# A graph transformer kernel: an edge sort cut into fifteen pieces and spread over the work around it

## The diff under test

VectorE's sort becomes a set of functions called at fifteen places: stages 1 to 15 ahead of the table preparation, the next 21 in its wait for TensorE, then pieces that alternate between columns (across partitions) and lines (within rows). TensorE's transposes of the keys are placed between tiles of the passes, in the same program order as the tiles, and ScalarE's copies with them. Keys and values come ahead of the queries; the keys' exponentials run among the queries' tiles and the queries' among those of h0. The attention's weights load, and are turned, ahead of the table preparation; x loads behind the edge lists' round trip through DRAM. The flags are made between the statistics and the normalisation of x. The loops of the three passes are unrolled.

```diff
@@ sync: order of loads
-            sp.wait_ge(S("x_cleared"), 1)
-            load(X[:, 0:T - 1, :], ..., "ld_x")
-            load(X[0:TAIL, T - 1, :], ..., "ld_x")
             sp.wait_ge(S("packed"), 1)
...
             load_prep(MAIN, 0)
-            store_slots(MAIN, 0)
-            sp.wait_ge(S("sorted"), 1)
-            sp.dma_start(pk["f"]..., srtV).then_inc(S("pkf_st"), 16)
-            sp.wait_ge(S("prep_done"), 1)
-            for i, (w, n) in enumerate((("L0_mix_Wq", 2), ("L0_mix_Wkv", 4), ("L0_mix_Wproj", 2))):
-                load(wraw[:, o:o + n, :], ..., "ld_wraw")
+            sp.wait_ge(S("x_cleared"), 1)
+            load(X[:, 0:T - 1, :], ..., "ld_x")
+            load(X[0:TAIL, T - 1, :], ..., "ld_x")
             layer_weights(0)
+            for i, (w, n) in enumerate((("L0_mix_Wq", 2), ("L0_mix_Wkv", 4), ("L0_mix_Wproj", 2))):
+                load(wraw[:, o:o + n, :], ..., "ld_wraw")
+            store_slots(MAIN, 0)
...
                 if g == 0:
+                    sp.wait_ge(S("sorted"), 1)
+                    sp.dma_start(pk["f"]..., srtV).then_inc(S("pkf_st"), 16)
                     sp.wait_ge(S("pkf_st"), 16)
@@ vector: the pieces
-            sort_edges()
+            def key_turn_out(at_, k):
+                L(ts(keys[1 - at_][:, :], keys[at_][:, :], signs[:, 8 + k:9 + k], None, ALU.mult))
+                tell("keys_out")
+            def key_columns(k):
+                v.wait_ge(S("keys_in"), 2 * k + 1)
+                key_merge(1 - turned_keys()[2 * k], 2 << k)
+                tell("keys_out")
+            def key_lines(k):
+                v.wait_ge(S("keys_in"), 2 * k + 2)
+                at_ = key_merge(1 - turned_keys()[2 * k + 1], SC)
+                if k < 6:
+                    key_turn_out(at_, k + 1)
+                else:
+                    L(v.tensor_copy(srtV, keys[at_][:, :]))
+                    tell("sorted")
+            keys_at = key_rows(key_signs(), 1, 5)
@@ vector: the order
-            consts_of(MAIN, 0)
-            flags_of(MAIN, 0)
+            consts_of(MAIN, 0, more_rows)      # key_turn_out(key_rows(keys_at, 6, 8), 0)
             v.wait_ge(S("ld_x"), 32)
+            norm_stats()
+            key_columns(0)
             score_weights(0, *GATS[0])
+            flags_of(MAIN, 0)
             norm(0, nodes(R2))
-            v.wait_ge(S("q_copied"), 1)
-            elu1(R4[:, 0:2 * T * P], "q")
+            key_lines(0)
+            for k in range(1, 5):
+                key_columns(k)
+                key_lines(k)
+            key_columns(5)
             v.wait_ge(S("kv_copied"), 1)
             elu1(R1[:, 0:T * C], "k")
             L(v.memset(V0[:, :, :, 128:129], 1.0))
             tell("k_ready")
+            key_lines(5)
             v.wait_ge(S("ctx_ps"), 1)
...
             tell("ctx_ready")
+            key_columns(6)
+            v.wait_ge(S("q_copied"), 1)
+            elu1(R4[:, 0:2 * T * P], "q")
+            tell("q_ready")
+            key_lines(6)
             v.wait_ge(S("h_copied"), 1)
             split_scores(0, *GATS[0])
@@ scalar
+            def after_kv(t):
+                if t % 3 == 1:
+                    key_copy(3 + t // 3)
+            def after_q(t):
+                if t == 4:
+                    key_copy(11)
+                if t % TB == TB - 1:
+                    elu_exp(t // TB)
+            def after_h0(t):
+                if t == 4:
+                    key_copy(13)
+                if t % TB == TB - 1 and t < T - 1:
+                    elu_exp(4 + t // TB)
             consume(s, "wT", ...)
             tell("wT_ready")
+            key_copy(0)
             node_std(0)
+            key_copy(1)
             to_xt(0)
+            key_copy(2)
+            consume(s, "kv", kv, after_kv)
             tell("kv_copied")
+            consume(s, "q", ..., after_q)
+            tell("q_copied")
+            key_copy(12)
+            consume(s, "h0", ..., after_h0)
+            tell("h_copied")
@@ tensor
-            turn_keys()
-            prepare(MAIN, 0)
             pe.wait_ge(S("ld_wraw"), 48)
             fill(pe, "wT", w_turn)
+            pe.wait_ge(S("wT_ready"), 1)
+            prepare(MAIN, 0)
+            turn_keys(0)
+            turn_keys(1)
             x_turn("xT0", nodes(R2), 1, "norm_block")
             pe.wait_ge(S("xt_ready"), 1)
-            fill(pe, "q", q_rows)
-            product("kv", ..., 512)
+            turn_keys(2)
+            product("kv", ..., 512, lambda t: turn_keys(3 + t // 3) if t % 3 == 1 else None)
+            fill(pe, "q", q_rows, lambda t: turn_keys(11) if t == 4 else None)
+            turn_keys(12)
             pe.wait_ge(S("k_ready"), 1)
             context(K0, ...)
             pe.wait_ge(S("ctx_ready"), 1)
-            product("h0", ..., C + 16)
+            product("h0", ..., C + 16, lambda t: turn_keys(13) if t == 4 else None)
+            pe.wait_ge(S("q_ready"), 1)
             fill(pe, "mixo", mixo)
```

More of the change, by code:

```diff
@@ L91, in _passes @@
         if g == 0:
-            out += [("q", 2 * TB * 2), ("kv", T), ]
+            out += [("kv", T), ("q", 2 * TB * 2)]
         out.append((f"h{g}", T))
@@ L254, in build @@
         SC = FFN.edges // P
-        srtV = R4[:, 6400:6400 + SC].bitcast(I32)
+        srtV = R3[:, 8448:8448 + SC].bitcast(I32)
         srtT = R4[:, 6400 + SC:6400 + 2 * SC].bitcast(I32)
@@ L289, in build @@
         tileI = R1[:, 6420:6420 + MAIN.slots // 2].bitcast(I32)
-        wraw = R1[:, 0:2048].rearrange("p (o c) -> p o c", o=8)
+        wraw = R4[:, 0:2048].rearrange("p (o c) -> p o c", o=8)
         wT = R3[:, 6400:8448].rearrange("p (k o m) -> p k o m", k=2, o=8)
@@ L390, in loop, with consume @@
                 self.n = n0 + per * count
-        def consume(eng, name, fn):
+        def consume(eng, name, fn, after=None):
             base, n = BASE[name]
-            if n == T:
+            if n == T and not after:
                 with eng.Fori(0, T // TB) as i:
@@ L404, in consume, with fill @@
                     fn(t, t % TB).then_inc(S("bank_free"), 1)
+                    if after:
+                        after(t)
             eng.wait_ge(S("bank_free"), base + n)
-        def fill(eng, name, fn):
+        def fill(eng, name, fn, after=None):
             base, n = BASE[name]
@@ L425, in _ @@
             load(srtV, A["L0_ffn_edge_index"][1].rearrange("(p c) -> p c", p=P), "ld_fedges")
-            sp.wait_ge(S("x_cleared"), 1)
-            load(X[:, 0:T - 1, :], A["x"][0:(T - 1) * P, :].rearrange("(t p) c -> p t c", p=P), "ld_x")
-            load(X[0:TAIL, T - 1, :], A["x"][(T - 1) * P:N, :], "ld_x")
             sp.wait_ge(S("packed"), 1)
@@ L487, in _ @@
             load_prep(MAIN, 0)
-            store_slots(MAIN, 0)
-            sp.wait_ge(S("sorted"), 1)
-            sp.dma_start(pk["f"][0:FFN.edges].rearrange("(p c) -> p c", p=P), srtV).then_inc(S("pkf_st"), 16)
-            sp.wait_ge(S("prep_done"), 1)
-            for i, (w, n) in enumerate((("L0_mix_Wq", 2), ("L0_mix_Wkv", 4), ("L0_mix_Wproj", 2))):
-                o = (0, 2, 6)[i]
-                load(wraw[:, o:o + n, :], A[w].rearrange("(o p) c -> p o c", p=P), "ld_wraw")
             def flat(name):
@@ L515, in layer_weights @@
                     load(att_row(g, q), flat(wnames[g][q + 1]).unsqueeze(0).to_broadcast((P, c)), "ld_gw")
+            sp.wait_ge(S("x_cleared"), 1)
+            load(X[:, 0:T - 1, :], A["x"][0:(T - 1) * P, :].rearrange("(t p) c -> p t c", p=P), "ld_x")
+            load(X[0:TAIL, T - 1, :], A["x"][(T - 1) * P:N, :], "ld_x")
             layer_weights(0)
+            for i, (w, n) in enumerate((("L0_mix_Wq", 2), ("L0_mix_Wkv", 4), ("L0_mix_Wproj", 2))):
+                o = (0, 2, 6)[i]
+                load(wraw[:, o:o + n, :], A[w].rearrange("(o p) c -> p o c", p=P), "ld_wraw")
+            store_slots(MAIN, 0)
             row(2, "L0_gnn_b2", "ld_b")
@@ L545, in _ @@
                 if g == 0:
+                    sp.wait_ge(S("sorted"), 1)
+                    sp.dma_start(pk["f"][0:FFN.edges].rearrange("(p c) -> p c", p=P), srtV).then_inc(S("pkf_st"), 16)
                     sp.wait_ge(S("pkf_st"), 16)
@@ L700, in _, with key_stage, key_halves, key_merge @@
             L(tt(srtV, srtV, srtT, ALU.bitwise_or))
-            def sort_edges():
+            def key_stage(lo, hi, lo_x, hi_x, to):
+                B = lo.shape[-1] * 2
+                y = keys[to].rearrange("p (n b) -> p n b", b=B)
+                L.all([tt(y[:, :, 0:B // 2], lo, hi_x, ALU.min), tt(y[:, :, B // 2:B], lo_x, hi, ALU.max)])
+            def key_halves(x, B):
+                x = x.rearrange("p (n b) -> p n b", b=B)
+                return x[:, :, 0:B // 2], x[:, :, B // 2:B]
+            def key_merge(at_, B):
+                while B > 1:
+                    lo, hi = key_halves(keys[at_][:, :], B)
+                    key_stage(lo, hi, lo, hi, 1 - at_)
+                    at_, B = 1 - at_, B // 2
+                return at_
+            def key_signs():
```

(79 more changed lines are left out.)

## The program it belongs to

```python
edge_index = jnp.stack([src, dst])          # 50000 edges
xn = _layernorm(x, axis=-1)
x = x + _L0_gnn_ref(xn, edge_index, ...) + _L0_mix_ref(xn[None], Wq, Wkv, Wproj, bproj)[0]
x = x + _L0_ffn_ref(..., L0_ffn_edge_index)[0]   # 32768 edges, unsorted, GAT over 2048 nodes

def _L0_mix_ref(x, Wq, Wkv, Wproj, bproj):       # 8 heads of 32 channels
    q = einsum('bnc,oc->bno', x, Wq);  k, v = einsum('bnc,oc->bno', x, Wkv)   # split in heads
    q = jax.nn.elu(q) + 1.0
    k = jax.nn.elu(k) + 1.0
    D_inv = 1.0 / maximum(einsum('bhnd,bhd->bhn', q, k.sum(axis=2)), 1e-06)
    context = einsum('bhnd,bhne->bhde', k, v)
    attn = einsum('bhnd,bhde->bhne', q, context) * D_inv[..., None]
    return einsum('bnc,oc->bno', attn, Wproj) + bproj
```

## Baseline

| | before |
|---|---|
| median of 3 runs | 3651.5 us (3650.37 to 3656.62) |
| the profiled execution's own time | 3648.48 us |
| its span | 3645.6 us |
| TensorE busy | 2368.3 us (65%) |
| VectorE busy | 1975.4 us (54%) |
| GpSimd busy | 1650.8 us (45%) |
| ScalarE busy | 870.1 us (24%) |
| mean granted TensorE clock | 0.759 of full speed |

### Its profile

One profiled execution on the slowest core, in us unless ns is written; L12 is line 12 of the kernel. 1 busy time (PEld: TensorE's weight loads), 2 busy tenths in 40 slices (PEclk: granted clock), 3 DMA queues, 4 the chain that ended last, 5 costly groups with the idle time before them and its releaser, 6 DMA issues.

```text
span 3645.6 us, 44307 instructions
## 1 busy us (share of the span) xinstructions
PE 2368.3 (65%) x11309; PEld 1743.2 (48%) x11310; DVE 1975.4 (54%) x5111; ACT 870.1 (24%) x2269; POOL 1650.8 (45%) x1673
## 2 busy tenths in 40 slices
PE   1287367677765677775466669996567777753394
PEld 0146244454543455554455557874445554443262
DVE  6523567777764454547344442226757777786332
ACT  0042021121133555554112122221111211110020
POOL 0000547777707777770677710000177777710202
PEclk9798578888787888886555569998777787786555
DMA  1301334444414444440111120000244444402133
GB/s 49 113 14 58 93 86 132 127 127 131 121 63 125 136 129 135 129 129 14 42 36 35 30 66 0 0 0 0 71 127 125 126 131 125 131 20 47 54 103 111
DMA packets 148929, 299.89 MB, mean 82 GB/s; under 512 B 35878, under 2 KB 90585, under 8 KB 148595
## 3 DMA queue, kind: packets, MB, share of 16 engines
q0 software_dynamic: 75360, 188.47, 19.7%
q1 hardware_dynamic: 73492, 110.50, 9.6%
HBM read 266.41 MB, written 32.44 MB: 82 GB/s over the span
## 4 chain that ended last, share of the span: by engine, by line
PE 33%; POOL 26%; DVE 17%; issue 13%; DMA 5%; ACT 3%; DVEq 1%; SPq 1%; POOLq 0%; ACTq 0%; PEldq 0%
POOL arena L633 25%; PE PS L1843 9%; PE PS L1944 5%; PE PS L1954 5%; DMA arena<-tab,idx 3%; PE PS L1750 3%; PE PS L1684 2%; PE PS L2032 2%; DVE keys L718 2%; PE PS L2026 2%; DVE arena L999 1%; PE PS L1771 1%; DVE arena L1018 1%; DVE MA L681 1%; PE PS L1903 1%
## 5 line engine op out<-in xcount | busy, mean ns | idle before, releaser
L633 POOL DMA_INDIRECT arena<-tab,idx x1608 | 1595.6, 992 | 1605.4 <-issue 845.7
L1843 PE MATMUL PS<-arena,oneh 128*128 128x272 f32 (+1 forms) x3216 | 1041.6, 485 | 222.9 <-DVE arena L999 147.4
L1843 PEld LDWEIGHTS PS<-arena,oneh 128*128 128x128 f32 x3216 | 744.1, 260 | 458.7 <-DVE arena L999 207.6
L1018 DVE TENSOR_TENSOR arena<-arena,PS 128x272 f32 (+1 forms) x804 | 314.3, 391 | 182.7 <-PE PS L1843 89.9
L999 DVE TENSOR_TENSOR arena<-arena 128x512 f32<-128x512 f32 (+1 forms) x584 | 306.9, 567 | 29.5 <-DVE MB L681 10.7
L1419 ACT ACTIVATE oneh<-PS 128x1024 f32<-128x1024 bf16 x204 | 209.0, 1025 | 435.0 <-PE PS L1790 434.0
L681 DVE TENSOR_TENSOR_SCAN MA<-flN,sS 128x128 f32<-128x128 bf16 x102 | 43.4, 426 | 442.1 <-ACT sS L1419 442.1
L1684 PE MATMUL PS<-ident,arena 128*128 128x128 f32 (+4 forms) x447 | 94.3, 366 | 236.4 <-DVEq L678 86.5
L1790 PE MATMUL PS<-identB,onehT 128*128 128x128 bf16 x1632 | 145.9, 241 | 90.6 <-DVE onehT L930 48.1
L1684 PEld LDWEIGHTS PS<-ident,arena 128*128 128x128 f32 (+4 forms) x447 | 76.0, 193 | 262.0 <-issue 80.8
L1257 DVE SCALAR_TENSOR_TENSOR X<-PS,gates,X 128x256 f32 x100 | 48.3, 483 | 258.7 <-PE PS L1954 258.7
(11 more groups left out here) (338 smaller groups left out, 3071.8 us busy)
## 6 DMA issues: line engine op xcount, KB each, us to landing
onehT<-rel_rows_m SPq DMA_DIRECT2D x84, 512.0 KB, 4.2
arena<-tab,idx POOLq DMA_INDIRECT x1608
tab<-arena SPq DMA_DIRECT2D x15, 660.0 KB, 3.4
onehT<-rel_rows_f SPq DMA_DIRECT2D x18, 512.0 KB, 3.7
xs<-arena SPq DMA_DIRECT2D x1, 7168.0 KB, 23.2
arena<-xs SPq DMA_DIRECT2D x14, 512.0 KB, 4.0
ys<-arena SPq DMA_DIRECT2D x14, 512.0 KB, 3.0
arena<-in_L_ffn_W SPq DMA_DIRECT2D x3, 2048.0 KB, 11.1
```

Of the source, the lines that this page charges most:

```text
L633: pool.indirect_dma_start(out=R[:, j, u, 0:c + 8], out_offset=None, in_=tab[g], in_offset=bass.IndirectOffsetOnAxis(ap=idx[:, j, u:u + 1], ...
L1018: tt(a, a, bank(k % 4)[:, 0:c + 16], ALU.add).then_inc(S("step_done"), 1)
L1843: ins = mm(bank(k % 4)[:, 0:c + 16], oneh[:, u // G, u % G, :], R[:, j, u, 0:c + 16], start=(u % 2 == 0), stop=(u % 2 == 1))
```

## Forecast, written ahead of the run

One serial chain before the first gather was taken as the only bound on that stretch. Gains of 77 and 17 us less 6 lost make 88 us less: 3564 us predicted, range 3548 to 3588.

## Timing with the edit

Run time went down by 2.4%.

The kernel after takes 3566.32 us (median of four runs, 3563.36 to 3567.22) against 3651.18 us before (median of four runs, one more than ahead of the prediction): a ratio of 0.9763 with a 95% interval of 0.9749 to 0.9777, 84.9 us less. The profiled execution took 3567.22 us, its span is 3564.5 us. The engines' busy times are nearly those of before (VectorE 1978.1 us, ScalarE 869.1 us), and TensorE's is 27 us longer (2395.5 us): nothing was saved, the work lies closer together. Counted in the diff, the sort is cut into sixteen calls, not fifteen: two within the rows, then seven across the partitions and seven within the rows by turns.

What follows compares the result with a forecast made beforehand.

Steps and rivals of the forecast that it cites:

- Keys and values were to start at 115, 77 us gained: Front of the kernel: keys and values start at 115 us, where the queries started at 191.88, gaining 77 us.
- The gate that was named: Ahead of the table preparation: attention weights land behind the 3.2 MB of x and are turned first, put at 39 us.
- From the attention's start to the context 95.5 us were to become 78: 17 gained: Queries' start to context, 95.5 us to 78: keys' exponentials hide behind queries, a line piece holds the context back 5 us.
- Keys and values were to take 47 us, four waits of 2 us among them: Keys-and-values pass, 36.1 us before: line pieces of 6.3 us against 4.4 for three tiles, four TensorE waits, eight pairs turned.
- Behind the context 6 us were to be lost: Behind the context: queries' exponentials share the projection's 23 us and the last line piece delays the attention output; 6 us lost.
- The sum, 77 + 17 - 6 = 88: Whole kernel: gains of 77 and 17 us less a loss of 6 us make 88 us less.
- all later work would shift with it: Behind the output's turn, which moves from 348.39 to near 260 us: all later work shifts equally, 88 us less.
- The way to slower: Attention: TensorE, stopped at every turn, falls to 0.50 clock; roughly 96 us of products double, ending near 3660 us; slower 0.03.

## Looking back

### Why the prediction was right

The main cause: before the first gather the kernel is one serial chain, and 88.3 us of it were taken out of the path by overlap. The sort in pieces is the largest single part, but less than half: with the whole sort put back in front and all else left as it is after, the kernel took 3605.4 us, 39.1 above the 3566.3 of the change and 46.6 below the 3651.9 of before. The other 46.6 us are the new order of loads, flags, keys and queries, which hides work without a single piece of the sort. The unrolled loops, which that kernel also has, show no gain where it can be read: the 100 matmul records of h0, the GAT's projection, took 23.20 us before and 23.20 there.

Step by step, as the turn points of the chain show it (start in us, one profiled execution of each):

| | before | whole sort in front | after |
|---|---|---|---|
| first matmul of the table preparation | 102.30 | 101.97 | 37.10 |
| first product of the attention | 191.88 | 171.50 | 113.20 |
| context | 287.36 | 241.33 | 194.03 |
| turn of the attention's output | 348.39 | 302.22 | 260.12 |
| median of the whole kernel | 3651.2 | 3605.4 | 3566.3 |

- *Keys and values were to start at 115, 77 us gained.* It was 113.20, 78.7 us earlier than the queries before. The gate that was named, the attention's weights behind x, is the one that the chain shows: they landed at 32.84 us (24.82 + 8.02), and the preparation began at 37.10 where 39 was said. By the middle column 20.4 us of the 78.7 need no sort in pieces (191.88 to 171.50): weights loaded early, and the statistics of x in the wait for the receivers. With the flags made ahead of the statistics again, the kernel took 3576.4 us, 10.1 more; the early weights were not run by themselves.
- *From the attention's start to the context 95.5 us were to become 78: 17 gained.* It became 80.8 (113.20 to 194.03): 14.7 gained. Of this, the new order gained 25.7 alone (69.8 us with the sort in front: 171.50 to 241.33) and the pieces gave back 11.0. With the exponentials taken out of the tile passes again the kernel took 3584.6 us, 18.3 more.
- *Keys and values were to take 47 us, four waits of 2 us among them.* The pass took 49.3, and the step behind the 47 was wrong. The 36.1 us read before as the whole pass are 80 of its 100 matmul records; TensorE had run the first five tiles, 8.85 us, ahead, during the queries' exponentials. All 25 tiles take 43.2 us, and 43.9 to the first product of the queries (they did in the kernel with the sort in front). What the pieces add is 5.4 us of pass time, not 11, and TensorE is idle 2.1 us in it (49.26 less 47.17), not 8. A tile takes 1.72 us (5.17 for three), not 1.47 (4.4 for three), so three tiles nearly cover a line piece. A base too small by 7 us and a cost too large by about 5 nearly cancelled: that the 47 came out within 2.3 us is luck.
- *Behind the context 6 us were to be lost.* From the context to the turn of the output 61.0 us became 66.1: 5.1 lost. The last line piece (232.27 us) stands in the chain there, as said. Not foreseen was what followed it: TensorE had waited 4.9 us for VectorE, the granted clock was 0.50 from 240.88 to 245.66 us, and the second group of five tiles of the output took 4.78 us; in the kernel with the sort in front it took 2.53, at 1.00.
- The sum, 77 + 17 - 6 = 88, against 78.7 + 14.7 - 5.1 = 88.3 in the trace; the agreement is closer than that of its terms. That all later work would shift with it did not hold in full: the medians differ by 84.9, the two profiled spans by 81.1. At the start of the first edge loop (a group of eight aggregation matmuls at 471.61 us before and 384.91 after) 86.7 us were left (1.1 of the difference went in the turn itself, 7.79 us against 6.70 before, its granted clock 0.81 against 1.00); the remainder went in the edge loops and behind them. The mean granted clock was 0.749 in this execution and 0.759 before; whether that is the reason was not tried.
- *The way to slower, TensorE at the 0.50 clock through the attention,* came only in small: the granted clock was 0.97 in the pass of keys and values, 0.99 in that of the queries and 1.00 in that of h0. It was 0.50 in the 5.4 us where TensorE waits for a line piece, in the first 4 us of the context behind it (the context began at 0.50 with the sort in front, too), and for the five tiles of the output just named, where it cost 2.3 us.

What the pieces cost inside the attention is settled by the two last columns: the attention from its first product to the turn of its output takes 146.9 us with them and 130.7 without. The 16.2 us are the 5.4 in the pass of keys and values, 5.4 for the line piece ahead of the context, and 6.0 from h0 to the output's turn (260.12 - 209.54 against 302.22 - 257.59; 2.3 of them the lower clock behind the last piece), less small gains. So 58.3 us earned in front became 42.1 at the turn, and 39.1 in the median. In front, too, not all of the 64.9 us by which the preparation starts earlier remain: 3.0 go to slower slot matmuls and 3.0 to the wait for the first line piece. The first 3.0 are no price of the pieces: with the exponentials taken out of the tile passes, where the program is the same up to there, the slot matmuls took 12.05 us and the attention started at 111.21.

Undoing one part at a time gives 39.1 for the sort's places, 18.3 for the exponentials and 10.1 for the flags, 67.5 of the 84.9 us; the rest, the early weights, keys ahead of queries, and what the parts do to each other, was not run by itself.

### What to carry to other kernels

A long serial piece of work moved off the front earns what the next gate lets through, here 58 of the 87 us that the sort held at the front, and pays again at each place where an engine that works in order must wait for a piece; so test the change of order without the pieces before all is put down to them. Read a pass's length by its count of records: those before the chain's line may have been done ahead, in free buffers. And put a statistic or any other ready work between a load's issue and the wait for it.

### What was not expected of the hardware

The 24 slot matmuls of the table preparation, the same in all five traces, took 12.67 us before, 12.00 with the whole sort in front, 12.05 with the exponentials taken out of the tile passes, 14.96 after and 18.03 with the flags ahead of the statistics. The last is the slowest although the granted clock reads 1.00, its upper level of 2.4 GHz, through all of it; over the 12.00 us it reads 0.85. The line's own view in the slowest kernel gives the durations (minimum, median, maximum in ns):

```profile
L1762 PE MATMUL PS<-arena x24: 534/954/1116, 44.9 to 62.4; 128*128 128x448 f32 x18, 16*128 16x448 f32 x6
```

and in the kernel before, where the granted clock reads 1.00 from 110.40 to 123.10 us as well:

```profile
L1715 PE MATMUL PS<-arena x24: 534/540/1112, 110.4 to 122.5; 128*128 128x448 f32 x18, 16*128 16x448 f32 x6
```

The same form stands at 540 ns as a median in one trace and at 954 in the other. VectorE's sort beside it is not the reason, for with the exponentials taken out the same stages run beside these matmuls, from 46.19 to 57.28 us:

```profile
L1762 PE MATMUL PS<-arena x24: 534/539/1115, 44.6 to 56.1; 128*128 128x448 f32 x18, 16*128 16x448 f32 x6
```

954 to 540 is 1.77 to 1; five tiles of the attention's output took 4.78 us at a recorded 0.50 and 2.53 at 1.00, 1.89 to 1. So the slow matmuls look like ones at the lower level that the record does not show; that is argued, and no run here shows what the clock really was. The Trainium skill, "TensorE: Matmul & The Clock Gate", section "Seeing it yourself", warns that the clock's trace events have been seen to be unreliable; the two medians fit that.
